# The last stage of a four-layer network, rewritten as one pipeline of tiles

### Which function is being tuned?

```python
def _L3_ffn_ref(x, w_gate, w_up, w_down):
    def _weight_quant(w):
        scale = 1.0 / jnp.clip(jnp.mean(jnp.abs(w)), 1e-05)
        wq = jnp.clip(jnp.round(w * scale), -1.0, 1.0) / scale
        return w + jax.lax.stop_gradient(wq - w)

    def _act_quant(x):
        scale = 127.0 / jnp.clip(jnp.max(jnp.abs(x), axis=-1, keepdims=True), 1e-05)
        xq = jnp.clip(jnp.round(x * scale), -128.0, 127.0) / scale
        return x + jax.lax.stop_gradient(xq - x)

    def _bitlinear(x, w):
        return jnp.einsum('bsi,oi->bso', _act_quant(x), _weight_quant(w))
    gate = jax.nn.silu(_bitlinear(x, w_gate))
    up = _bitlinear(x, w_up)
    return _bitlinear(gate * up, w_down)
...
x = x + _L3_ffn_ref(_layernorm(x, axis=-1), L3_ffn_w_gate, L3_ffn_w_up, L3_ffn_w_down)
```

### What was edited?

The stage is written out without loops, by tiles: while tile n is multiplied and measured, tile n - 1 is transposed and finished, and tile n + 1 gets its gate and up products. Scaling and the addition of the rounding constant move from VectorE to one pass of ScalarE, for hidden tiles and input rows; the subtraction and the upper bound go to GpSimd, in place of ScalarE and VectorE. The lower bound of -128 goes away, as the scaled values don't go below -127. The factor 1/127 is folded into the floor's instruction. The weights are measured, scaled and rounded one matrix after the other, with the first products after the second, and the third matrix inside the pipeline. TensorE gets products without use (`warm`) ahead of its first real ones, and two buffers for the transposed rows. Each pair of output tiles is sent as soon as it is done, and `closing` is gone.

```diff
+        up_round = work.take("up_round", [P, 1])
+        down_round = work.take("down_round", [P, 1])
...
-        unit_level = work.take("unit_level", [P, mats])
...
-        x_t = work.take("x_t", [P, CT, 2 * P], BF16)
+        x_t = [work.take(f"x_t{k}", [P, CT, 2 * P], BF16) for k in range(2)]
...
-        up_unit = [work.take(f"up_unit{k}", [P, 2]) for k in range(2)]
+        up_unit = [[work.take(f"up_unit{k}{s}", [P, 2]) for s in range(2)] for k in range(2)]
...
+        @block.sync
+        def _(sp):
+            for p in range(pairs):
+                sp.wait_ge(stored.sem, stored.at(0, 2 * p + 2))
+                sp.dma_start(kit.dram["out"][:, 2 * p:2 * p + 2, :], kit.x[:, 2 * p:2 * p + 2, :]
+                             ).then_inc(sent_out.sem, 16)
+            sp.wait_ge(sent_out.sem, sent_out.at(0, pairs))
         @block.gpsimd
         def _(pool):
+            def rows_whole(p):
+                pool.wait_ge(n_rounded.sem, n_rounded.at(0, p + 1))
+                pool.wait_ge(flipped.sem, flipped.at(0, p))
+                pool.tensor_scalar(n_int[:, :, :], n_in[:, :, :], ROUND, LEVELS, ALU.subtract, ALU.min
+                                   ).then_inc(n_whole.sem, 1)
+            def make_whole(n):
+                pool.wait_ge(rounded.sem, rounded.at(0, n + 1))
+                pool.wait_ge(turned_out.sem, turned_out.at(0, n - 1))
+                pool.tensor_scalar(hid_int[n % 2][:, :], hid[n % 2][:, :], ROUND, LEVELS, ALU.subtract, ALU.min
+                                   ).then_inc(whole.sem, 1)
             pool.memset(ones[:, :], 1.0).then_inc(zeroed.sem, 1)
...
+            pool.memset(up_round[:, :], ROUND).then_inc(zeroed.sem, 1)
+            pool.memset(down_round[:, :], -ROUND).then_inc(zeroed.sem, 1)
             pool.tensor_copy(ident[:, :], kit.ident[:, :]).then_inc(zeroed.sem, 1)
...
+            for p in range(2):
+                root(p)
+                rows_whole(p)
+            for n in range(NT):
+                ahead = n // 2 + 2
+                if n % 2 == 0 and ahead < pairs:
+                    root(ahead)
+                make_whole(n)
+                if n % 2 and ahead < pairs:
+                    rows_whole(ahead)
         @block.scalar
         def _(act):
+            def round_rows(p):
+                act.wait_ge(normed.sem, normed.at(0, 5 * p + 4))
+                for i in range(2):
+                    last = act.activation(n_in[:, i, :], n_in[:, i, :], ACT.Identity, bias=up_round[:, :],
+                                          scale=scale[:, i:i + 1])
+                last.then_inc(n_rounded.sem, 1)
+            def flip_out(p):
+                act.wait_ge(flipped.sem, flipped.at(0, p + 1))
+                act.wait_ge(up.sem, up.at(0, 4 * (p - 1)))
+                act.activation(x_t[p % 2][:, :, :], ps_t[:, :, 0:2 * P], ACT.Identity).then_inc(shaped.sem, 1)
+            def bend(n):
+                act.wait_ge(up.sem, up.at(0, 2 * n + 1))
+                act.wait_ge(normed.sem, normed.at(0, 5 * (n // 2) + 5))
+                act.wait_ge(hid_cut.sem, hid_cut.at(0, 5 * (n - 2) + 1))
+                act.activation(bent_out[n % 2][:, :], ps_g[:, :], ACT.Silu, scale=up_unit[0][n // 2 % 2][:, n % 2:n % 2 + 1]
+                               ).then_inc(bent.sem, 1)
+            def round_hid(n):
+                one = slice(n % 2, n % 2 + 1)
+                act.wait_ge(hid_cut.sem, hid_cut.at(0, 5 * n + 4))
+                act.activation(hid[n % 2][:, :], hid[n % 2][:, :], ACT.Identity, bias=up_round[:, :],
+                               scale=h_scale[:, one]).then_inc(rounded.sem, 1)
+            def turn_out(n):
+                act.wait_ge(turned_out.sem, turned_out.at(0, n + 1))
+                act.wait_ge(gathered.sem, gathered.at(0, n))
+                act.activation(hid_t[:, :, :], ps_h[:, :, :], ACT.Identity).then_inc(leaf_high.sem, 1)
+            def lift(k):
+                act.wait_ge(planted.sem, planted.at(0, 4 * k + 4))
+                act.activation(w[:, k * mat:(k + 1) * mat], w_raw[:, k * mat:(k + 1) * mat], ACT.Identity,
+                               bias=down_round[:, :]).then_inc(shifted.sem, 1)
+            act.wait_ge(zeroed.sem, zeroed.at(0, 4))
             for k in range(mats):
...
+                act.activation(w[:, k * mat:(k + 1) * mat], w_raw[:, k * mat:(k + 1) * mat], ACT.Abs,
+                               accum_out=magnitude[:, k:k + 1]).then_inc(weighed.sem, 1)
+            round_rows(0)
+            lift(0)
             flip_out(0)
...
+            lift(1)
+            bend(0)
+            round_rows(1)
+            flip_out(1)
+            for n in range(NT):
+                ahead = n // 2 + 2
+                if n + 1 < NT:
+                    bend(n + 1)
+                if n:
+                    turn_out(n - 1)
+                round_hid(n)
+                if n == 0:
+                    lift(2)
+                if n % 2 and ahead < pairs:
+                    round_rows(ahead)
+                if n % 2 == 0 and n and n // 2 + 1 < pairs:
+                    flip_out(n // 2 + 1)
+            turn_out(NT - 1)
         @block.vector
         def _(dve):
...
+            def statistics(p):
...
+            def norm(p):
+                dve.wait_ge(rooted.sem, rooted.at(0, p + 1))
+                dve.wait_ge(n_whole.sem, n_whole.at(0, p))
                 for i in range(2):
                     last = dve.tensor_scalar(n_in[:, i, :], kit.x[:, p * 2 + i, :], mean_var[:, i, 0:1],
                                              rstd[:, i:i + 1], ALU.subtract, ALU.mult)
                 last.then_inc(normed.sem, 1)
...
+            def size(p):
+                dve.wait_ge(normed.sem, normed.at(0, 5 * p + 1))
                 dve.tensor_reduce(most[:, :], n_in[:, :, :], AX.X, ALU.max, apply_absolute_value=True
                                   ).then_inc(normed.sem, 1)
...
+                dve.wait_ge(normed.sem, normed.at(0, 5 * p + 2))
+                dve.tensor_scalar(most[:, :], most[:, :], FLOOR, 1.0 / LEVELS, ALU.max, ALU.mult).then_inc(normed.sem, 1)
+                dve.wait_ge(normed.sem, normed.at(0, 5 * p + 3))
                 dve.reciprocal(scale[:, :], most[:, :]).then_inc(normed.sem, 1)
...
+            def units(p):
+                dve.wait_ge(bent.sem, bent.at(0, 2 * (p - 1)))
+                dve.wait_ge(planted.sem, planted.at(0, 5))
+                dve.tensor_scalar(up_unit[0][p % 2][:, :], most[:, :], unit[:, 0:1], None, ALU.mult)
+                dve.tensor_scalar(up_unit[1][p % 2][:, :], most[:, :], unit[:, 1:2], None, ALU.mult
                                   ).then_inc(normed.sem, 1)
...
+            def gauge(k):
+                one = slice(k, k + 1)
+                dve.wait_ge(totalled.sem, totalled.at(0, k + 1))
+                dve.tensor_scalar(unit[:, one], ps_y[:, one], 1.0 / (P * mat), FLOOR, ALU.mult, ALU.max
+                                  ).then_inc(planted.sem, 1)
+                dve.wait_ge(planted.sem, planted.at(0, 4 * k + 1))
+                dve.reciprocal(w_scale[:, one], unit[:, one]).then_inc(planted.sem, 1)
+            def plant(k):
+                m, one = w_raw[:, k * mat:(k + 1) * mat], slice(k, k + 1)
+                dve.wait_ge(planted.sem, planted.at(0, 4 * k + 2))
+                dve.tensor_scalar(m, m, w_scale[:, one], 1.0, ALU.mult, ALU.min).then_inc(planted.sem, 1)
+                dve.wait_ge(planted.sem, planted.at(0, 4 * k + 3))
+                dve.tensor_scalar(m, m, -1.0, ROUND, ALU.max, ALU.add).then_inc(planted.sem, 1)
+            def hide(n):
+                dve.wait_ge(up.sem, up.at(0, 2 * n + 2))
+                dve.wait_ge(bent.sem, bent.at(0, n + 1))
+                dve.wait_ge(whole.sem, whole.at(0, n - 1))
+                dve.scalar_tensor_tensor(hid[n % 2][:, :], ps_u[:, :], up_unit[1][n // 2 % 2][:, n % 2:n % 2 + 1],
+                                         bent_out[n % 2][:, :], ALU.mult, ALU.mult).then_inc(hid_cut.sem, 1)
+            def measure(n):
+                h, one = hid[n % 2][:, :], slice(n % 2, n % 2 + 1)
+                dve.wait_ge(hid_cut.sem, hid_cut.at(0, 5 * n + 1))
                 dve.tensor_reduce(h_most[:, one], h, AX.X, ALU.max, apply_absolute_value=True).then_inc(hid_cut.sem, 1)
...
+                dve.wait_ge(hid_cut.sem, hid_cut.at(0, 5 * n + 2))
+                dve.tensor_scalar(h_most[:, one], h_most[:, one], FLOOR, 1.0 / LEVELS, ALU.max, ALU.mult
+                                  ).then_inc(hid_cut.sem, 1)
+                dve.wait_ge(hid_cut.sem, hid_cut.at(0, 5 * n + 3))
+                dve.wait_ge(rounded.sem, rounded.at(0, n - 1))
                 dve.reciprocal(h_scale[:, one], h_most[:, one]).then_inc(hid_cut.sem, 1)
...
+                dve.wait_ge(stored.sem, stored.at(0, n - 1))
+                dve.tensor_tensor(y_unit[:, one], h_most[:, one], unit[:, 2:3], ALU.mult).then_inc(hid_cut.sem, 1)
+            def store(n):
+                t = kit.x[:, n, :]
```

(201 more changed lines are left out.)

84 lines of the change are left out of this document (5 added, 79 removed).

### Where does the old version spend its time?

How to read it: one execution, slowest core, us unless ns; L and a number is a source line. 1 busy time by engine, 2 the same in 40 slices (tenths; PEclk the granted TensorE clock), 3 DMA queues, 4 the chain that set the end, 5 groups by cost and what they waited for, 6 DMA issues and landing times. The chain is left out here.

```text
span 2732.4 us, 50157 instructions
## 1 busy us (share of the span) xinstructions
PE 2253.7 (82%) x18680; PEld 1740.8 (64%) x18688; DVE 1780.3 (65%) x3314; ACT 1084.2 (40%) x1696; POOL 569.5 (21%) x691
## 2 busy tenths in 40 slices
PE   0899989899989978999878888999888878886444
PEld 0666668756658747999845447888544567775322
DVE  6466656556655466787657775776577767665675
ACT  0344435344435343666434433433243421113433
POOL 2233331122211143332133320101122200002000
PEclk9999999899999898999989998999899989989666
DMA  2111110000010223666311100000000000010000
GB/s 78 45 70 69 69 47 13 16 5 8 8 39 12 66 78 112 223 217 214 108 32 37 32 8 4 9 6 6 19 15 14 15 5 2 2 49 1 0 0 31
DMA packets 40458, 121.91 MB, mean 45 GB/s; under 512 B 5800, under 2 KB 20799, under 8 KB 31872
## 3 DMA queue, kind: packets, MB, share of 16 engines
q1 hardware_dynamic: 31728, 76.19, 8.0%
q0 software_dynamic: 8592, 43.85, 4.7%
HBM read 90.91 MB, written 29.10 MB: 44 GB/s over the span
## 5 line engine op out<-in xcount | busy, mean ns | idle before, releaser
L616 DVE TENSOR_REDUCE a_top<-a_ps_unit 128x4 f32<-128x1024 f32 x128 | 157.0, 1226 | 188.3 <-PE a_ps_unit L758 187.6
L528 ACT ACTIVATE b_probs<-b_ps_unit 128x1024 f32<-128x1024 f32 x128 | 131.3, 1026 | 283.2 <-PE b_ps_unit L776 282.4
L616 DVE TENSOR_REDUCE b_top<-b_ps_unit 128x4 f32<-128x1024 f32 x128 | 156.9, 1226 | 111.4 <-PE b_ps_unit L758 111.1
L528 ACT ACTIVATE a_probs<-a_ps_unit 128x1024 f32<-128x1024 f32 x128 | 131.9, 1030 | 245.4 <-PE a_ps_unit L780 245.4
L776 PE MATMUL b_ps_unit<-b_qk 32*128 32x256 f32 x1024 | 93.3, 433 | 58.9 <-DVE b_top L616 37.0
L429 POOL TENSOR_TENSOR b_o_lo<-b_o_one,b_o_hi 128x256 fp32r<-128x256 f32 x64 | 46.7, 729 | 374.4 <-ACT b_o_hi L534 374.4
L637 DVE RECIPROCAL a_o_one<-a_ps_out 128x256 f32<-128x256 f32 x64 | 111.9, 1749 | 6.8 <-PE a_ps_out L814 5.7
L429 POOL TENSOR_TENSOR a_o_lo<-a_o_one,a_o_hi 128x256 fp32r<-128x256 f32 x64 | 47.0, 735 | 328.3 <-ACT a_o_hi L534 328.3
L129 PE MATMUL experts_ps_h<-experts_x_t_hi,w_hi 128*128 128x256 f32 x368 | 107.8, 293 | 9.2 <-DVE experts_x_t_lo L2077 9.2
L776 PE MATMUL a_ps_unit<-a_qk 32*128 32x256 f32 x1024 | 91.4, 425 | 28.6 <-DVE a_top L616 16.4
L635 DVE RECIPROCAL b_o_one<-b_o_one 128x256 f32<-128x256 f32 x64 | 112.2, 1753 | 2.2
(11 more groups left out here) (531 smaller groups left out, 7574.3 us busy)
## 6 DMA issues: line engine op xcount, KB each, us to landing
regions<-a_zero SPq DMA_DIRECT2D x16, 1024.0 KB, 5.5
late_w_raw_up<-w_up SPq DMA_DIRECT2D x7, 1028.0 KB, 6.7
late_w_raw_down<-w_down SPq DMA_DIRECT2D x7, 1024.0 KB, 5.1
results<-experts_y_out SPq DMA_DIRECT2D x23, 256.0 KB, 4.1
x<-x SPq DMA_DIRECT2D x2, 2048.0 KB, 8.9
raw<-w_f SPq DMA_DIRECT2D x32, 128.0 KB, 2.2
raw<-w_tree SPq DMA_DIRECT2D x16, 256.0 KB, 2.7
raw<-w_swiglu SPq DMA_DIRECT2D x16, 240.5 KB, 2.8
```

Of the source, the lines that this page charges most:

```text
L528: act.activation(probs[t][:, :, :], ps_unit[:, :, S:2 * S], ACT.Exp, scale=scale).then_inc(exped.sem, 1)
L616: dve.tensor_reduce(top[:, i, :].rearrange("p (j r) -> p j r", r=32)[:, :, at_top], ps_unit[:, :, 0:S], AX.X, ALU.max).then_inc(maxed.sem, 1)
```

### How long did it take before?

| | before |
|---|---|
| median of 3 runs | 2730.57 us (2722.01 to 2735.77) |
| the profiled execution | 2734.24 us, its span 2732.4 us |
| mean granted TensorE clock | 0.928 of 2.4 GHz |
| first and last instruction of the stage | 2552.03 and 2725.49 us |
| busy from 2588 to 2708 us | PE 61.41, DVE 88.02, ACT 46.33, POOL 4.18 us |

### What was predicted before the run?

It took the last stage for a chain in which VectorE would nearly set the pace at 11.8 us a pair; 50 + 4.5 - 2.5 - 1 + 4 = 55, plus 2, gave 57 us less: 2673 us, between 2660 and 2690.

### Faster or slower?

The kernel now needs 1.4% less time.

The changed kernel takes 2690.72 us by the median of four runs (2689.58 to 2696.94), beside 2730.36 us before (2722.01 to 2735.77). The ratio is 0.9859, with a 95% interval from 0.9842 to 0.9877: 1.4% faster, 39.6 us. The span of the profiled execution is 2687.9 us, where it was 2732.4 us.

A forecast was written before the change was run, and what follows sets the result against it.

The forecast's parts named there:

- The stage is a chain: Last stage: no single engine fills the time; 19.0 us pass between VectorE's first products of successive pairs, VectorE's work about 13.6.
- VectorE's work falls to about 10.8 us a pair: Last stage: moving scaling and rounding (2.9 us) and input-row passes (1.5 us) off VectorE leaves about 10.8 us a pair.
- GpSimd's pass takes about 1.2 us: Hidden tile's new GpSimd pass of 1024 columns, priced at twice the 611 ns cast of 512.
- The chain ScalarE, GpSimd, TensorE, ScalarE: Finishing a hidden tile across these engines takes about 4.5 us, beside VectorE's next tile, so VectorE nearly sets the pace.
- The ring: The tile chain ScalarE, GpSimd, TensorE, ScalarE, returning to its start with each tile; forecast at about 4.5 us a tile.
- the 49.5 us forecast: Pipeline's middle: 50 us from shorter pairs, 2 us from the last pair's smaller gaps, less 2.5 us for the third matrix.
- The first hidden tile comes 4.5 us earlier: Stage start: product one begins after two weight matrices instead of three, moving the first hidden tile from 2572.94 to about 2568.5.
- TensorE's clock rises: TensorE in the last stage: more work in less time should raise its granted clock from 0.67; no size given.
- The output's end gives back 4 us: Stage end: with only the last pair left to store, 6.6 us from output issue to span end becomes about 3 us.
- the longer tail costs 1 us: Tail of the stage: an added GpSimd step costs 1 us.
- The strongest way to slower: GpSimd and VectorE disturb each other on SBUF, pass 5 us or more: pair 20 us, kernel 2742 us; slower overall 0.02.
- the forecast of 11.8 us a pair: Pipeline pace with some waits for the product left: 6.7 us less a pair, over seven and a half pairs 50 us.

### Why was the prediction wrong?

The forecast was 57 us less, 2673 us with 2690 as the upper end. Measured were 39.6 us less and 2690.72 us: the direction held, the size didn't, and the time lies just outside. Times of the stage below run from its first instruction to the end of the span, in one profiled execution of each kernel, and "between the hidden products" means from VectorE's first to its last product for a hidden tile.

Main cause of the measured outcome: the new order by tiles, with its new start and end, made the stage faster without any relief of VectorE in the hidden tiles, and GpSimd's rounding pass, at 3.62 us a tile, took part of that back. With the hidden tiles' scaling and rounding put back on VectorE and ScalarE in the new order, the stage took 133.0 us, 47.4 us less than the 180.4 us before; with the pass on GpSimd the change reached 141.6 us, only 38.8 us less. The medians of these two kernels, 2685.2 and 2690.7 us, lie too close to tell apart. With only the second rounding pass moved to ScalarE the stage took 125.4 us and the kernel 2675.9 us, and there the medians do differ.

- *The stage is a chain and not one busy engine.* Right. VectorE was busy 105.5 of 139.4 us between the hidden products before, and no engine is busy more than 72.7 of 102.8 us after.
- *VectorE's work falls to about 10.8 us a pair, gaps included.* Close. Its busy time fell from 123.6 to 88.9 us in the stage, and with GpSimd's pass cut to a bare cast a pair took 10.4 us.
- *GpSimd's pass takes about 1.2 us, twice a cast of 512 columns.* This is the step that failed. It took 3.62 us. The comparison was with a cast, and the pass does arithmetic: with the same columns and types a bare cast took 1.04 to 1.23 us (one of 2.07), the subtraction alone 2.77 us, subtraction and minimum 3.62 us. The scaling from 512 to 1024 columns was sound, the choice of the row was not: in the same trace a subtraction over 512 columns on GpSimd took 1.27 us, twice the 0.61 us of the cast. The Trainium skill, in "GPSIMD Engine Reference", section "4.1 Engine selection", calls one-input elementwise work on GpSimd "roughly line-rate". The cast agrees, at about 1.0 ns a column; the pass with arithmetic, at 2.7 ns with one operation and 3.5 ns with two, does not, and the measurement decides.
- *The chain ScalarE, GpSimd, TensorE, ScalarE takes about 4.5 us a tile and runs beside VectorE.* The ring was seen rightly and mis-sized by the same term. It took 6.57 us (3.62 + 2.95) in the last tiles and 6.6 to 7.2 us before them (8.0 us the first), more than VectorE's 5.2 us a tile (half of the 10.4), so it set the pace where VectorE was meant to. A pair took 12.4 to 13.9 us, the first 14.9 us, instead of 11.8, and between the hidden products the change saved 36.6 us instead of the 49.5 us forecast (50 and 2 less 2.5): 13 us of the miss.
- *The first hidden tile comes 4.5 us earlier.* Wrong: it came 1.8 us later into the stage, 6.3 us of the miss. The products did start after two matrices, but the written order of TensorE put the transposes of the second pair's rows ahead of the up product of tile 0, and those rows come through VectorE, ScalarE and 1.92 us of GpSimd. With the two swapped, the first hidden product came 17.9 us into the stage: 4.8 us earlier than in the changed kernel and 3.0 us earlier than before the change. The last 1.5 us of the forecast stay unexplained.
- *TensorE's clock rises.* Right: granted 0.68 before and 0.85 after, between the hidden products. What it is worth wasn't measured apart.
- *The output's end gives back 4 us, the longer tail costs 1 us.* Right in kind: 4.5 us and 0.4 us.
- *The strongest way to slower: GpSimd and VectorE disturb each other and the pass takes 5 us or more.* The pass was in fact three times as long as forecast, but disturbance isn't why: it took 3.62 us in the last tiles too, where VectorE idled for 2.0 to 4.5 us of each ring. One pass of 16 was disturbed (4.64 us).

The two misses were tested together: with the pass on ScalarE and the up product first, the kernel took 2670.54 us and the stage 121.4 us. They account for the gap: 57 less 13 less 6.3 leaves 38 us, and 38.8 us of the stage were measured. Yet the forecast of 11.8 us a pair wasn't right for its own premise either: with a pass of 1.1 us a pair took 10.4 us and the stage 112.7 us, 28.8 us below the change, although its first hidden product came as late as in the changed kernel. The forecast comes to a stage of 123.4 us (180.4 less 57), 18.2 us below the change. TensorE's granted clock, 0.95 between the hidden products in that kernel, may be part of it. Its one execution took 2659.4 us, at the lower edge of the range.

What stays open: what holds most pairs at 12.3 us or more with the pass on ScalarE; and why the 2,540 us ahead of the stage differ by 11 us between executions. That difference is as large as most effects here, so medians of the whole kernel couldn't separate the change from three of its variants, and the stage times rest on one profiled execution each. How much of the order's gain belongs to the order by tiles, the weights one by one, the products without use or the risen clock wasn't tried apart. Nor was the plainest repair of the ring: in the last tiles ScalarE copied tile n out of PSUM before it rounded tile n + 1, whose scale had been ready for 2.0 us, and the other way round wasn't tried.

### What carries over to other kernels?

Price an operation on another engine from a row of the same kind of operation there, with as many arithmetic steps, and not from a cast. Here a subtraction of 512 columns on GpSimd took 1.27 us where the cast took 0.61 us. Where the profile has no such row, give the price as a range and see what its upper end does to the longest ring. Work moved off a busy engine still sits in the chain of every tile: what counts is the ring that returns to the slow pass, through the written order of the engine that feeds it. When a start is rewritten, walk each engine's written order from the first product, since one early step that waits for later data holds up all behind it.

### What did the runs show of the hardware?

- GpSimd over 128 x 1024 in SBUF, f32 in and bf16 out: cast 1.04 us at best, `tensor_scalar` with one operation and a constant 2.77 us, with two 3.62 us. ScalarE did the same subtraction in 1.15 us.
- GpSimd and VectorE delay each other at moments. The first pass of GpSimd began while VectorE was in the last scaling pass over the weights and took 1.0 us more than the rest. After:

```profile
2574.29 1.23 DVE L3381 TENSOR_SCALAR w_ternary<-w_ternary 128x2048 f32<-128x2048 f32 x1
2574.37 4.64 POOL L3248 TENSOR_SCALAR ternary_hid_int<-ternary_hid 128x1024 bf16<-128x1024 f32 x1 [2.06 <-ACT ternary_hid L3290]
...
2616.50 1.48 DVE L3347 TENSOR_SCALAR ternary_n_in<-x,ternary_mean_var,ternary_rstd 128x256 f32<-128x256 f32 x2
2616.80 3.63 POOL L3248 TENSOR_SCALAR ternary_hid_int<-ternary_hid 128x1024 bf16<-128x1024 f32 x1 [0.79 <-ACT ternary_hid L3290]
...
2644.34 3.63 POOL L3248 TENSOR_SCALAR ternary_hid_int<-ternary_hid 128x1024 bf16<-128x1024 f32 x1 [0.42 <-ACT ternary_hid L3290]
2645.64 0.73 DVE L3347 TENSOR_SCALAR ternary_n_in<-x,ternary_mean_var,ternary_rstd 128x256 f32<-128x256 f32 x2
```

The other way round, VectorE's two normalising instructions took 1.48 us where a GpSimd pass began 0.3 us behind their start, and 0.73 us where one had been running for 1.3 us already. That isn't a rule of the moment in the pass: with the upper bound left out of GpSimd's pass, they took 1.50 us in a pass that had been running for 1.4 us, and ended 0.1 us behind it:

```profile
2605.41 2.78 POOL L3248 TENSOR_SCALAR ternary_hid_int<-ternary_hid 128x1024 bf16<-128x1024 f32 x1
...
2606.83 1.50 DVE L3347 TENSOR_SCALAR ternary_n_in<-x,ternary_mean_var,ternary_rstd 128x256 f32<-128x256 f32 x2
```

The Trainium skill, in "SBUF — State Buffer", section "SBUF: two separate sides", describes the port pair of the two engines as an exclusive lock: a VectorE operation in a two-port mode or a GpSimd operation, whichever starts first, has it for the whole instruction, and the other "fully blocks". The first pair of rows agrees: GpSimd's pass was longer by about the time that VectorE still had to go. The pair at 2616 us shows no block for a whole GpSimd pass: VectorE lost 0.75 us and went on while the pass still ran for 2.4 us. No row shows in which mode these instructions ran, and when VectorE is let in stays open.
